# Part of the second triangular inverses moved to GpSimd, and the state's decay split between ScalarE and GpSimd

**Trace summary.** One profiled execution on the slowest core, in us unless ns is written; L12 is line 12 of the kernel. 1 busy time (PEld: TensorE's weight loads), 2 busy tenths in 40 slices (PEclk: granted clock), 3 DMA queues, 4 the chain that ended last, 5 costly groups with the idle time before them and its releaser, 6 DMA issues.

```text
span 1292.1 us, 25555 instructions
## 1 busy us (share of the span) xinstructions
PE 1176.3 (91%) x8142; PEld 545.6 (42%) x8142; DVE 840.7 (65%) x1522; ACT 546.6 (42%) x1300; POOL 518.7 (40%) x663
## 2 busy tenths in 40 slices
PE   6899999999999979999999999996898666899978
PEld 3333333333333334444444564554443344555544
DVE  4556666666666630264545464489998999888876
ACT  1145545444555531122222225562214778855531
POOL 1277777777777730000000002289101222466620
PEclk9999999999999989999999979999999889999989
DMA  5388888888888853300000155168626722544421
GB/s 201 133 259 258 259 260 256 262 266 260 263 259 257 260 167 129 130 0 1 1 0 1 33 179 112 34 149 181 161 73 186 132 44 50 137 91 80 82 89 64
DMA packets 213498, 186.08 MB, mean 144 GB/s; under 512 B 146112, under 2 KB 171968, under 8 KB 213411
## 3 DMA queue, kind: packets, MB, share of 16 engines
q1 hardware_dynamic: 186050, 97.48, 27.4%
q0 software_dynamic: 25920, 84.96, 21.3%
q10 hardware_dynamic: 1440, 2.62, 0.5%
HBM read 153.12 MB, written 31.89 MB: 143 GB/s over the span
## 4 chain that ended last, share of the span: by engine, by line
PE 50%; DVE 16%; DMA 13%; issue 11%; POOL 4%; ACT 2%; DVEq 1%; POOLq 0%; SPq 0%; ACTq 0%
DMA arena<-P_scratch,arena 11%; PE psum L850 8%; PE psum L855 8%; DVE arena L1371 4%; PE psum L879 4%; POOL arena L433 3%; PE psum L1024 3%; PE psum L780 3%; PE psum L826 3%; PE psum L1085 3%; PE psum L755 3%; PE psum L1041 3%; PE psum L993 3%; DVE xt L1374 2%; PE psum L1010 2%
## 5 line engine op out<-in xcount | busy, mean ns | idle before, releaser
L433 POOL DMA_INDIRECT arena<-P_scratch,arena x324 | 309.8, 956 | 109.2 <-issue 90.7
L780 PE MATMUL psum<-arena 128*128 128x512 f32 x648 | 312.2, 619 | 19.0 <-DVE arena L1172 17.7
L1172 DVE TENSOR_TENSOR arena<-psum,arena 128x512 f32<-128x512 f32 x324 | 218.8, 690 | 146.6 <-DMA arena<-P_scratch,arena 123.4
L528 ACT ACTIVATE arena<-arena 128x512 f32<-128x512 f32 x324 | 202.2, 630 | 213.7 <-DVE arena L1172 203.5
L780 PEld LDWEIGHTS psum<-arena 128*128 128x128 f32 x648 | 114.7, 191 | 216.9 <-DVE arena L1172 116.5
L439 POOL MEMSET accT<- 128x5120 f32 x1 | 4.4, 4364 | 322.1 <-DMA arena<-GW_scratch 322.1
L879 PE MATMUL psum<-arena,hT 128*128 128x512 f32 x280 | 125.7, 608 | 3.8 <-ACT arena L652 3.8
L475 POOL TENSOR_TENSOR arena<-accT 128x128 f32<-128x128 f32 x80 | 37.2, 465 | 199.4 <-ACT accT L679 107.0
L850 PE MATMUL psum<-arena 128*128 128x512 f32 x240 | 108.0, 593 | 0.6 <-ACT arena L547 0.6
L855 PE MATMUL psum<-arena,hT 128*128 128x512 f32 x240 | 107.9, 592 | 0.0
L793 PE MATMUL psum<-arena 128*32 128x512 f32 x648 | 86.9, 608 | 2.9 <-ACT arena L528 2.9
(11 more groups left out here) (207 smaller groups left out, 1598.2 us busy)
## 6 DMA issues: line engine op xcount, KB each, us to landing
arena<-ea_T SPq DMA_DIRECT2D x27, 768.0 KB, 6.4
arena<-P_scratch,arena POOLq DMA_INDIRECT x324, 3.8
X_scratch<-xt SPq DMA_DIRECT2D x2, 2560.0 KB, 9.3
KV_scratch<-arena SPq DMA_DIRECT2D x20, 256.0 KB, 2.9
L_scratch<-arena SPq DMA_DIRECT2D x20, 256.0 KB, 3.7
A_scratch<-arena SPq DMA_DIRECT2D x20, 256.0 KB, 4.2
arena<-KV_scratch SPq DMA_DIRECT2D x80, 64.0 KB, 1.9
accT<-X_scratch SPq DMA_DIRECT2D x80, 64.0 KB, 2.1
```

The lines of the kernel that those rows point to most:

```text
L433: nc.gpsimd.indirect_dma_start(pg[:, k % PGN, :], None, P_dram, bass.IndirectOffsetOnAxis(ap=srci[:, k:k + 1], axis=0)).then_inc(landed[k ...
L528: nc.scalar.activation(rl[:, k % RLN, :], pg[:, k % PGN, :], ACT.Relu).then_inc(S["relu_ok"], 1)
L780: nc.tensor.matmul(psum[:, k % RB, :], ea[:, k // LAST % 2, (k % LAST) * TP:(k % LAST + 1) * TP], a["w1e"], start=True, stop=True).then_in ...
L1172: nc.vector.tensor_tensor(pg[:, slot, :], psum[:, k % RB, :], pg[:, slot, :], ALU.add)\
```

**Starting point.**

| what | us |
|---|---|
| median of 3 runs (1289.49 to 1297.83) | 1290.73 |
| profiled execution, its own time | 1293.86 |
| its span | 1292.1 |
| first inverses on VectorE, from the trace | 915.8 to 979.5 |
| seven columns of the second half | 980.4 to 990.9 |
| last projections leave PSUM (ScalarE, L622) | 988.6 to 989.2 |
| first product of chunk 0 (L993) | 991.2 |
| chunks 0 to 15, then chunks 16 to 39 | to about 1120, then to about 1240 |

**Reference program.**

```python
def step(S, x):
    qt, kt, vt, bt, gt = x
    S = S * jnp.exp(gt)[..., None, None]
    kv = jnp.einsum('bhk,ebhkv->ebhv', kt, S)
    delta = (vt[None] - kv) * bt[..., None]
    S = S + kt[None, :, :, :, None] * delta[..., None, :]
    ot = jnp.einsum('bhk,ebhkv->ebhv', qt * scale, S)
    return (S, ot)
```

**Change tried.** GpSimd computes the first 12 columns of the second half of inverses, with the same operations and products of its own, as soon as its work for the attention matrices is done. VectorE takes columns 13 to 30, two of them ahead of the chunks, the rest in two steps a chunk. In chunks 0 to 15 ScalarE scales half 0 of the state and GpSimd half 1.

```diff
-AHEAD = 7
+AHEAD = 2
+PARTED = 12
...
+        prod2 = accf[:, 5120:5120 + QG * C * C // 4]
...
+            def first_columns():
+
+                XT = systems[1]
+                pool.wait_ge(S["l_in1"], 16 * QG)
+                pool.wait_ge(S["at_ok"], NC)
+                st.then(nc.gpsimd.memset(XT.rearrange("p q n i -> p q (n i)")[:, :, ::C + 1], 1.0))
+                for j in range(1, PARTED + 1):
+                    left = C - 1 - j
+                    pr = prod2[:, 0:QG * j * left].rearrange("p (q n i) -> p q n i", q=QG, n=j)
+                    st.then(nc.gpsimd.tensor_tensor(pr, XT[:, :, j, j + 1:C][:, :, None, :].to_broadcast([128, QG, j, left]),
+                                                    XT[:, :, 0:j, j][:, :, :, None].to_broadcast([128, QG, j, left]), ALU.mult))
+                    ins = nc.gpsimd.tensor_tensor(XT[:, :, 0:j, j + 1:C], XT[:, :, 0:j, j + 1:C], pr, ALU.add)
+                    if j < PARTED:
+                        st.then(ins)
+                    else:
+                        ins.then_inc(S["inv_p"], 1)
+
+            first_columns()
             pool.wait_ge(S["z_mm"], 4 * TT)
...
             for c in range(SHARED):
-                for hh in range(2):
-                    sum_queries(c, c % 2, hh)
+                sum_queries(c, c % 2, 0)
+                decay_state(c, 1)
+                sum_queries(c, c % 2, 1)
             decay_state(SHARED, 0)
...
                 update_back(c, q, 0, n)
                 queries_back(c, q, 1, n)
-                if shared:
-                    decay_state(c, 1)
...
-                v.wait_ge(S[f"l_in{hf}"], 16 * QG)
-                steps.then(nc.vector.memset(XT.rearrange("p q n i -> p q (n i)")[:, :, ::C + 1], 1.0))
-                for j in range(1, C - 1):
+                if hf:
+                    v.wait_ge(S["inv_p"], 1)
+                    v.wait_ge(S["x_ok"], 1)
+                else:
+                    v.wait_ge(S["l_in0"], 16 * QG)
+                    steps.then(nc.vector.memset(XT.rearrange("p q n i -> p q (n i)")[:, :, ::C + 1], 1.0))
+                for j in range(PARTED + 1 if hf else 1, C - 1):
...
                 update(c, 1)
-                if rest:
-                    next(rest, None)
```

More of the change, by code:

```diff
@@ L244, in build @@
             "l_in0", "l_in1", "x_ok", "x_st", "x_in0", "x_in1", "kv_in0", "kv_in1", "a_in0", "a_in1", "kqs", "q_sum", "wgam_ok", *(f"{x}{hh}" for x in ("ks_mm", "qs_ok", "r_ok", "u_mm", "u_ok", "up_ok", "su_mm", "sd_ok", "s_ok", "o_mm") for hh in range(2)),
-            "o_ok0", "o_ok1", "g_st", "g_in", "cn_a", "cn_b", "core_ok", "cT_mm", "cT_ok", "out_mm", "out_ok", "out_st0", "zeros", "x1_st", "x1_in", "inv", "dve2", "bn_std", "bn_pre")}
+            "o_ok0", "o_ok1", "g_st", "g_in", "cn_a", "cn_b", "core_ok", "cT_mm", "cT_ok", "out_mm", "out_ok", "out_st0", "zeros", "inv_p", "x1_st", "x1_in", "inv", "dve2", "bn_std", "bn_pre")}
         landed = [sem(f"landed{k}") for k in range(PGN)]
```

**Effect.** Run time went up by 0.9%.

The changed kernel takes 1304.11 us (median of 4 runs, 1302.65 to 1305.45) against 1290.82 us before; the ratio is 1.009, 95% interval 1.0064 to 1.0115. It is 13 us slower, about 1%: the interval of the ratio lies on both sides of 1.01, and the two medians alone give 1.0103. The profiled execution has a span of 1302.1 us, before 1292.1.

The account below looks back on a forecast made before the run. VectorE's first inverses and steps ahead set the start of the chunks, and VectorE, busy 19.08 us of 20, bounds chunks 0 to 15. 21 us lost less 15 gained is 6 us slower: 1297 us, range 1278 to 1309.

Parts of the forecast that it names:

- GpSimd and VectorE hold each other up when both read SBUF alone: Beside the first inverses: GpSimd's 24 steps, 17,680 elements, take turns with VectorE's, adding 26 to 30 us.
- the sum: Whole kernel: 21 us lost before the chunks less 15 us gained in them, 6 us slower, 1297 us.
- the low end: GpSimd's rate of 1.5 to 1.7 ns an element, taken at 1.5: 26 us, first inverses ending near 1006 us.
- The chunks start near 1012 instead of 991.2, 21 us lost: Ahead of the chunks: first inverses end near 1006, two final products and four steps follow, 21 us lost.
- The step that failed: Start of the chunks: they open after VectorE's four steps of 1.4 us ahead, ten fewer than before.
- Chunks 0 to 15 gain 15 us: Chunks 0 to 15: 32 steps, not 46, save VectorE some 18 us; part is given back, 15 us gained.
- The split of the decay: Chunks 0 to 15: ScalarE and GpSimd share the state as in the later loop, at 5.0 us a chunk.
- within 1%, held likeliest: Whole kernel: time within 1% of before, chance 0.62; slower by over 1% 0.24, faster by over 1% 0.14.
- The way to the other side: Beside the first inverses: engines overlap over wide operations, chunks start at about 989.5, the 15 us remain, 1274 us.

**Why the prediction was right, and which term was mis-sized.**

**The main cause.** The change made the kernel 13 us slower because GpSimd's 12 columns ran beside VectorE's first inverses and the two engines took turns at SBUF. The first inverses took 93.5 us instead of 63.6, chunk 0's first solve, which needs them, came 28.9 us later, and the 17.4 us won in chunks 0 to 15 did not make up for it. With those 24 operations added to the kernel before and their results thrown away it took 1325.12 us against 1292.46; with them left out of the changed kernel it took 1275.35 us instead of 1304.11.

**GpSimd and VectorE hold each other up when both read SBUF alone, 26 to 30 us: right, but the sum went by the low end.** It was read from operations of 256 elements that took 0.58 and 0.83 us instead of 0.42, and held at 1200 elements: 3.0 to 3.2 us instead of 1.4. Measured were 29.9 us, 1.69 ns an element; the sum used 26.5 us, 1.5 ns an element, so the first inverses were put at 1006 us and ended at 1008.9. In the kernel before, VectorE's operations of the same 256 elements with one input in PSUM were not held up (0.42 us beside GpSimd). The Trainium skill, "SBUF — State Buffer", section "Who interferes with whom", says that a VectorE instruction with two SBUF inputs contends with a GpSimd instruction that reads SBUF, and that the one which comes second waits; the traces here agree, with VectorE steps of 1190 elements at 3.03 and 2.88 us beside GpSimd's and 1.40 us without.

**The chunks start near 1012 instead of 991.2, 21 us lost: this term was mis-sized; it measured 28.9 us.** These times are of chunk 0's first product, which came at 1015.65 us, 24.4 later than before; about 3 us of what is above 21 are the delay of the first inverses, taken at its low end. Another 4.4 us came behind the first product, a wait put at nothing. The step that failed took VectorE's own steps ahead as what opens the chunks, so that having four in place of fourteen bought back part of the delay. Chunk 0's first solve waits for the first inverses to go to DRAM and come back, 12.9 us after their last step, and came at 1021.84 us. In the kernel before it came at 992.96, 13.5 us after their last step and released by VectorE: the fourteen steps ended only just behind the way through DRAM, and having ten fewer won 0.6 us there and not the 5.5 of the sum (26.5 less 21). So the full delay of the first inverses reached chunk 0, whose first update moved from 994.18 to 1023.07 us. Setting eight steps ahead instead of four moved the first product by 5.5 us and this update by 1.5 only.

**Chunks 0 to 15 gain 15 us: right, a little low at 17.4 us** (124.6 to 107.1 us up to chunk 16). VectorE stayed the limit for most of them, and the fourteen steps taken out of them last 1.1 to 1.4 us each, 18 us together. TensorE's granted clock was higher too from 1040 to 1100 us (1.00 against 0.83 to 0.91), and its share of the gain was not tried. The split of the decay, forecast as part of this, gave almost nothing alone (1292.56 us against 1292.46; 1.1 us in the chunks) and 2 to 4 us together with the two steps a chunk (1304.11 us against 1307.80 with the whole decay on ScalarE, 2.4 us in the chunks).

**The sum: 6 us forecast, 13 us measured.** The range of 1278 to 1309 us held 1304.11. The slowdown lies at the edge of 1% (ratio 1.009, 1.0064 to 1.0115), so the runs do not decide between within 1%, held likeliest, and slower by more. In the profiled executions the terms are 28.9 us lost, 17.4 gained in the chunks and 1.5 at the end, together 10.0; the profiled execution of the kernel before was 3 us above its median, and where those 3 us lie is open.

**The way to the other side** was that the engines overlap at this width, 1274 us. They don't. The kernel from which GpSimd's 24 operations were left out took 1275.35 us, so that figure was about right for the change without the turn-taking.

**What to carry to other kernels.**

Two-input operations on SBUF tiles gained nothing here from being moved from a saturated VectorE to GpSimd beside it. VectorE got GpSimd's time added, 29.9 us for the 24 operations, while 24 of the same shapes took VectorE itself 23.1 us in the kernel before (the first 12 columns of the first inverses). What was gained came from the place of the work: it left the chunks, which 17.4 us show, and lengthened the stretch that they wait for. Such a move should pay where VectorE has idle time and the next stage waits for something else; no run here tried that. Before counting fewer steps ahead of a stage as time won, look in the chain for what the stage waits for: here it was a round trip through DRAM of 12.9 us, beside which all but 0.6 us of the ten steps saved were hidden.

**What the runs showed of the hardware that was not expected.**

- A GpSimd operation of 150 elements next to VectorE's steps shows 1.40 us in the trace (24 of them, 33.7 us busy), against 0.47 us for one of 128 elements in the chunks, and all 24 together cost VectorE only 3.4 us. The recorded length is mostly waiting, and busy time of these two engines side by side is no measure of work.
- TensorE stood idle for some 27 us ahead of chunk 0 and the granted clock of 1000 to 1020 us was 0.50 (the 1.2 GHz level), with 0.78 in the next 20 us. The first product after it took 1.11 us instead of 0.67, ahead of the wait for DRAM and so at no cost. No other price is seen: chunk 0 to 16 took 107.1 us after that idle time, and 108.0 us in the kernel without GpSimd's columns, where TensorE had no such gap. But the clock was not at its upper level (2.4 GHz) all through there either, 0.77 from 980 to 1000 us and 0.89 in the next 20, so the comparison does not settle what the low clock costs.
- TensorE paused 3.99 us in the middle of a solve in the kernel with eight steps ahead, waiting for nothing that the profile shows, while the issues of the next inverses' loads were under way. The two kernels with the 24 operations added to the kernel before show such a pause in the same chunk, 3.35 us with the wide operations and 3.37 with the small ones. The step between chunks 1 and 2 took 10.5 to 10.8 us in these three kernels, 8.6 in the kernel before and 7.2 in the changed one. Such a pause is larger than several of the differences judged here; what causes it was not tried.
